# A two-layer conditioned attention kernel: a new order of all engines and PSUM banks, and two bias rows as a load of their own

## The edit

All step numbers and nearly all bank numbers are new. The diff below keeps the entries of the norms, of GpSimd and of the first products. The bias rows of q and v leave the loads of the weights and become one load `rows0`; the load of `wk0` goes ahead of that of `by_seq`; VectorE waits for its own earlier memset before `mask0`. No arithmetic instruction is added, dropped or resized.

```diff
 "pe":
-        x_t0=(7, 19, 22, 39),
-        k0=(12, 28, 33, 52),
-        q0=(18, 40, 41, 59),
-        v0=(26, 76, 94, 108),
+        x_t0=(7, 17, 29, 50),
+        k0=(11, 24, 37, 72),
+        q0=(18, 30, 45, 83),
+        v0=(31, 51, 98, 111),
...
 "dve":
-        b_norm=(97, 124, 137, 170),
-        c_norm=(146, 171, 189, 219),
+        b_norm=(99, 128, 140, 167),
+        c_norm=(149, 173, 187, 218),
...
-        z_norm=(5, 17, 20, 37),
+        z_norm=(5, 15, 25, 47),
...
-        e_norm=(279, 293, 304, 310),
+        e_norm=(275, 293, 305, 311),
...
 "pool":
-        v1_zero=(106,),
-        mask1=(31,),
-        v1=(193, 242, 249, 266),
-        heads=(0,),
-        z_rstd=(3, 13, 16, 24),
-        masks=(21,),
-        x_bias=(61, 125, 155, 179),
-        k0_norm=(47, 62, 80, 102),
-        q0=(42, 56, 71, 87),
-        b_rstd=(92, 119, 132, 160),
-        c_rstd=(138, 168, 184, 217),
-        bias_v1=(147, 225, 236, 255),
-        x1_bias=(172, 198, 220, 232),
-        e_rstd=(273, 286, 300, 306),
+        v1_zero=(95,),
+        mask1=(55,),
+        v1=(195, 223, 269, 277),
+        heads=(4,),
+        z_rstd=(2, 13, 19, 40),
+        masks=(14,),
+        x_bias=(46, 48, 68, 86),
+        k0_norm=(35, 65, 80, 106),
+        q0=(38, 71, 74, 109),
+        b_rstd=(89, 123, 135, 161),
+        c_rstd=(141, 169, 182, 214),
+        bias_v1=(114, 202, 228, 233),
+        x1_bias=(199, 239, 244, 285),
+        e_rstd=(266, 287, 300, 306),
...
-        wq0_sb, wv0_sb, wo0_sb = sb("wq0_sb", [P, WK_SIZE + D]), sb("wv0_sb", [P, WK_SIZE + D]), sb("wo0_sb", [P, WO_SIZE + 3 * D])
+        wq0_sb, wv0_sb, wo0_sb = sb("wq0_sb", [P, WK_SIZE]), sb("wv0_sb", [P, WK_SIZE]), sb("wo0_sb", [P, WO_SIZE + 3 * D])
+        rows0_sb = sb("rows0_sb", [P, 2 * D])
...
                 for _ in turn(step, start["mask0"]):
+                    settle()
                     dve.wait_ge(mask0_in, 16)
...
                 for t in turn(step, start["q0"]):
                     dve.wait_ge(q0_ps, t + 1)
                     if t == 0:
-                        dve.wait_ge(wq0_in, 16)
+                        dve.wait_ge(rows0_in, 16)
...
                 for t in turn(step, start["v0"]):
                     dve.wait_ge(v0_ps, t + 1)
                     if t == 0:
-                        dve.wait_ge(wv0_in, 16)
+                        dve.wait_ge(rows0_in, 16)
...
             act.dma_start(mask0_i[:, :], mask0.rearrange("s n -> (s n)").unsqueeze(0)).then_inc(mask0_in, 16)
+            act.dma_start(wk0_sb[:, :], wk0).then_inc(wk0_in, 16)
             act.dma_start(by_seq_sb[:, :], by_seq).then_inc(by_seq_in, 16)
-            act.dma_start(wk0_sb[:, :], wk0).then_inc(wk0_in, 16)
             act.dma_start(wq0_sb[:, :], wq0).then_inc(wq0_in, 16)
+            act.dma_start(rows0_sb[:, :], rows0).then_inc(rows0_in, 16)
             act.dma_start(wv0_sb[:, :], wv0).then_inc(wv0_in, 16)
             act.dma_start(wo0_sb[:, :], wo0).then_inc(wo0_in, 16)
```

More of the change, by code:

```diff
@@ L52 @@
     "pe": dict(
-        x_t0=(7, 19, 22, 39),
-        k0=(12, 28, 33, 52),
-        q0=(18, 40, 41, 59),
-        v0=(26, 76, 94, 108),
[L57 to L78, removed]
+        x_t0=(7, 17, 29, 50),
+        k0=(11, 24, 37, 72),
+        q0=(18, 30, 45, 83),
+        v0=(31, 51, 98, 111),
+        cond=(9,),
+        qk_t=(44, 79, 94, 120),
+        att0=(57, 92, 110, 138),
+        y0=(70, 103, 118, 147),
+        film0=(61,),
+        film_t0=(82,),
+        y_t0=(102, 130, 144, 171),
+        out0=(125, 153, 168, 197),
+        x_t1=(152, 178, 190, 220),
+        k1=(158, 185, 210, 242),
+        q1=(164, 192, 209, 243),
+        film1=(131,),
+        scores=(174, 203, 229, 256),
+        film_t1=(150,),
+        v1=(179, 205, 231, 259),
+        probs_t0=(221, 252, 257, 281),
+        probs_t1=(208, 226, 249, 272),
+        y1_0=(236, 260, 274, 290),
+        y1_1=(237, 261, 282, 291),
+        y_t1=(284, 295, 307, 312),
+        out1_0=(301, 308, 313, 317),
+        out1_1=(309, 314, 318, 320),
     ),
@@ L81 @@
         v1_ones=(157,),
-        b_norm=(97, 124, 137, 170),
-        c_norm=(146, 171, 189, 219),
-        z_stats=(1, 8, 11, 15),
-        mask0=(2,),
-        z_norm=(5, 17, 20, 37),
-        cond_silu=(6,),
[L88 to L115, removed]
-        e_norm=(279, 293, 304, 310),
-        out=(313, 317, 321, 322),
+        b_norm=(99, 128, 140, 167),
+        c_norm=(149, 173, 187, 218),
+        z_stats=(1, 10, 12, 36),
+        mask0=(0,),
+        z_norm=(5, 15, 25, 47),
+        cond_silu=(6,),
+        k0_max=(16, 33, 56, 85),
+        k0_shift=(21, 39, 62, 88),
+        k0_rec=(32, 52, 75, 104),
@@ new lines @@
+        att0_sums=(23, 54, 58, 96),
+        q0=(27, 49, 59, 101),
+        q0_max=(28, 63, 66, 105),
+        cond=(20,),
+        v0=(43, 69, 107, 136),
+        att0=(67, 97, 115, 143),
+        y0_rec=(73, 112, 124, 151),
+        y0=(77, 113, 126, 154),
+        b_stats=(81, 117, 129, 155),
+        b_mv=(84, 121, 132, 159),
+        film0=(90,),
+        silu0=(122, 146, 165, 191),
+        x1=(133, 162, 175, 206),
+        c_stats=(137, 163, 177, 211),
+        c_mv=(139, 166, 180, 212),
@@ L118 @@
+        k1=(170, 196, 224, 251),
+        scores0_max=(184, 207, 241, 267),
+        scores0=(189, 219, 246, 271),
+        film1=(200,),
+        scores1_max=(181, 213, 234, 262),
+        scores1=(194, 216, 238, 265),
+        y1_rec=(247, 273, 289, 297),
+        y1=(250, 278, 292, 299),
+        e_stats=(254, 280, 294, 302),
+        e_mv=(264, 283, 298, 304),
+        e_norm=(275, 293, 305, 311),
+        out=(315, 319, 321, 322),
     ),
     "act": dict(
-        v1=(188, 208, 246, 260),
@@ L121 @@
[L121 to L135, removed]
+        v1=(188, 217, 240, 270),
@@ new lines @@
+        x_t0=(8, 22, 34, 60),
+        cond=(3,),
+        k0_e=(26, 42, 64, 93),
+        q0_e=(41, 76, 91, 116),
+        qk_t=(53, 87, 100, 127),
+        film_row0=(78,),
+        film0=(108, 134, 148, 176),
+        tanh0=(119, 142, 160, 186),
+        x_t1=(156, 183, 201, 227),
+        q1=(172, 198, 225, 253),
+        film_row1=(145,),
+        probs0=(193, 235, 248, 276),
+        probs1=(204, 222, 245, 268),
+        probs_t0=(232, 258, 263, 286),
+        probs_t1=(215, 230, 255, 279),
@@ L136 @@
         silu_set=(288,),
-        film1=(297, 303, 311, 316),
+        film1=(296, 303, 310, 316),
     ),
     "pool": dict(
-        v1_zero=(106,),
-        mask1=(31,),
-        v1=(193, 242, 249, 266),
-        heads=(0,),
-        z_rstd=(3, 13, 16, 24),
-        masks=(21,),
-        x_bias=(61, 125, 155, 179),
-        k0_norm=(47, 62, 80, 102),
-        q0=(42, 56, 71, 87),
-        b_rstd=(92, 119, 132, 160),
-        c_rstd=(138, 168, 184, 217),
-        bias_v1=(147, 225, 236, 255),
@@ L158 @@
 BANK = {
[L159 to L183, removed]
+    "x_t0": (1, 4, 1, 6),
+    "k0": (7, 0, 7, 0),
+    "q0": (1, 3, 4, 4),
+    "v0": (2, 0, 2, 3),
+    "cond_t": (2,),
+    "qk_t": (5, 6, 3, 7),
+    "att0": (1, 6, 0, 2),
+    "y0": (4, 6, 5, 1),
+    "film0": (3,),
+    "film_t0": (2,),
+    "y_t0": (5, 1, 7, 1),
+    "out0": (2, 3, 4, 5),
+    "x_t1": (4, 4, 4, 7),
+    "k1": (6, 1, 5, 3),
+    "q1": (3, 3, 1, 6),
+    "film1": (0,),
+    "scores0": (2, 2, 1, 4),
+    "film_t1": (0,),
+    "scores1": (5, 6, 3, 6),
+    "v1": (7, 4, 7, 1),
+    "probs_t0": (0, 0, 3, 3),
+    "probs_t1": (0, 6, 1, 7),
+    "y1": (0, 2, 0, 2),
+    "y_t1": (7, 4, 7, 2),
+    "out1": (0, 1, 4, 5),
 }
@@ L199, in turn, with build @@
     return [t for t, start in enumerate(starts) if start == step]
-def build(nc, first, x_rest, by_seq, mask0, wk0, wq0, wv0, wo0, w1, film_w0, film_w1, out):
+def build(nc, first, x_rest, by_seq, mask0, wk0, wq0, rows0, wv0, wo0, w1, film_w0, film_w1, out):
     with ExitStack() as ctx:
@@ L246, in build @@
         wk = [by_block(wk0_sb[:, :]), by_block(w1_sb[:, 0:WK_SIZE])]
-        wq0_k, wv0_k = by_block(wq0_sb[:, 0:WK_SIZE]), by_block(wv0_sb[:, 0:WK_SIZE])
+        wq0_k, wv0_k = by_block(wq0_sb[:, :]), by_block(wv0_sb[:, :])
         wqv1 = by_block(w1_sb[:, WK_SIZE:WK_SIZE + WQV_SIZE])
         wo = [by_block(wo0_sb[:, 0:WO_SIZE]), by_block(w1_sb[:, WK_SIZE + WQV_SIZE:W1_SIZE])]
-        row_bc = {"bq0": wq0_sb[:, WK_SIZE:WK_SIZE + D], "bv0": wv0_sb[:, WK_SIZE:WK_SIZE + D],
+        row_bc = {"bq0": rows0_sb[:, 0:D], "bv0": rows0_sb[:, D:2 * D],
                   "bo0": wo0_sb[:, WO_SIZE:WO_SIZE + D], "bo1": wo0_sb[:, WO_SIZE + D:WO_SIZE + 2 * D],
@@ L296, in build @@
         y1_rec, y1 = sb("y1_rec", [P, TILES, 2, PAIRS]), sb("y1", [P, TILES, D])
-        first_in, x_rest_in, by_seq_in, mask0_in, mask1_rows_in, wk0_in, wq0_in, wv0_in, wo0_in, w1_in = (
-            sem(n) for n in ("first_in", "x_rest_in", "by_seq_in", "mask0_in", "mask1_rows_in", "wk0_in", "wq0_in", "wv0_in", "wo0_in", "w1_in"))
+        first_in, x_rest_in, by_seq_in, mask0_in, mask1_rows_in, wk0_in, wq0_in, rows0_in, wv0_in, wo0_in, w1_in = (
```

(6 more changed lines are left out.)

## What the kernel has to compute

```python
# layer 0: linear attention, masked keys
xn = layernorm(x) * scale + bias
q, k, v = xn @ Wq + bq, xn @ Wk + bk, xn @ Wv + bv
k = where(mask == 1, -inf, k); v = where(mask == 1, 0, v)
q = softmax(q, over the head's channels); k = softmax(k, over the tokens)
y = q @ (k^T @ v)                                  # by head
scale, shift = split(silu(emb) @ film_emb_W + film_emb_b)
x = x + silu(layernorm'(y) * (1 + scale) + shift) @ film_out_W + film_out_b
# layer 1: softmax attention, the same normalisation, film and residual around it
att = softmax(q @ k^T + (1 - mask) * -1e6, over the keys)
y = att @ v
x = x + silu(layernorm'(y) * (1 + scale) + shift) @ out_w + out_b
```

## Where the time went without the edit

| What | Value |
|---|---|
| span of the profiled core; the 8 cores | 70.2 us; 68.5 to 70.2 us |
| TensorE matmul busy | 63.2 us (90%) |
| VectorE busy | 52.1 us (74%) |
| ScalarE busy | 46.0 us (66%) |
| GpSimd busy | 37.6 us (54%) |
| the chain that ended last, by engine | PE 37%, DVE 29%, ACT 17%, issue 8%, ACTq 4%, POOL 1% |
| ScalarE idle ahead of `x_t` (L928), waiting for the transposition on PE (L380) | 7.5 us, the longest of the waits 4.5 us |
| load of wq with its bias rows, wv with its bias rows, issue to landing | 384 KB 7.3 us, 384 KB 8.3 us |

### One profiled run, no edit

One profiled execution on the slowest core, in us unless ns is written; L12 is line 12 of the kernel. 1 busy time (PEld: TensorE's weight loads), 2 busy tenths in 40 slices (PEclk: granted clock), 3 DMA queues, 4 the chain that ended last, 5 costly groups with the idle time before them and its releaser, 6 DMA issues.

```text
span 70.2 us, 2190 instructions; the slowest of 8 cores (68.5 to 70.2 us)
## 1 busy us (share of the span) xinstructions
PE 63.2 (90%) x812; PEld 52.1 (74%) x812; DVE 52.1 (74%) x155; ACT 46.0 (66%) x143; POOL 37.6 (54%) x81
## 2 busy tenths in 40 slices
PE   3997999999899999787999998999999999949940
PEld 3995998999649777335895996899798987938620
DVE  2253854957869979999899999598799788694240
ACT  0087003969929674398621799927989999999800
POOL 5640398653926496569548464029975673353000
PEclk9999999999999999999999999999999999999999
DMA  0899977999994000000000000000000000000224
GB/s 0 241 132 301 312 257 190 290 294 313 290 308 179 5 9 0 0 0 5 0 9 0 0 0 0 0 9 0 0 9 0 0 9 0 0 0 0 75 82 143
DMA packets 2091, 6.07 MB, mean 87 GB/s; under 512 B 409, under 2 KB 1049, under 8 KB 1698
## 3 DMA queue, kind: packets, MB, share of 16 engines
q1 hardware_dynamic: 1488, 4.23, 19.9%
q10 hardware_dynamic: 594, 1.72, 8.9%
HBM read 5.41 MB, written 0.52 MB: 85 GB/s over the span
## 4 chain that ended last, share of the span: by engine, by line
PE 37%; DVE 29%; ACT 17%; issue 8%; ACTq 4%; POOL 1%
PE psum L388 7%; PE psum L610 5%; PE psum L407 5%; PE psum L380 4%; ACT k_e L957 3%; DVE scores_max L785 3%; DVE xn L678 3%; DVE k_par L778 3%; ACT probs_t L1007 3%; DVE scores L790 3%; PE psum L398 3%; ACT probs L1000 2%; DVE yn L678 2%; PE psum L376 2%; ACT L1011 2%
## 5 line engine op out<-in xcount | busy, mean ns | idle before, releaser
L928 ACT ACTIVATE x_t<-psum,first_sb 128x128 f32<-128x128 f32 x16 | 6.4, 461 | 7.5 <-PE psum L380 7.5
L398 PE MATMUL psum<-x_t,w_sb 128*128 128x128 f32 x64 | 8.0, 278 | 0.0
L398 PEld LDWEIGHTS psum<-x_t,w_sb 128*128 128x128 f32 x64 | 7.6, 191 | 0.4 <-issue 0.2
L936 ACT ACTIVATE h<-psum,film 128x64 f32<-128x64 f32 x16 | 5.2, 407 | 2.0 <-PE psum L380 2.0
L902 POOL TENSOR_TENSOR v<-v,bias_v 128x512 f32<-128x512 f32 x4 | 4.8, 1190 | 2.9 <-ACT v L986 2.9
L785 DVE TENSOR_REDUCE scores_max<-psum 128x8 f32<-128x512 f32 x8 | 5.4, 681 | 0.9 <-PE psum L567 0.9
L432 PE MATMUL psum<-ones_bf 128*128 128x128 bf16 x42 | 4.7, 313 | 1.1 <-DVE ones_bf L664 1.1
L1007 ACT COPY probs_t<-psum 128x512 f32<-128x512 f32 x8 | 4.3, 587 | 2.1 <-PE psum L579 2.1
L986 ACT ACTIVATE v<-psum,first_sb 64x128 f32<-64x128 f32 x16 | 5.0, 364 | 0.5 <-PE psum L546 0.5
L790 DVE TENSOR_TENSOR scores<-psum,scores_max 128x512 f32<-128x512 f32 x8 | 5.3, 679 | 0.0
L610 PE MATMUL psum<-w_sb,h_silu 128*128 128x256 f32 x16 | 4.3, 391 | 1.1 <-ACT h_silu L1020 1.0
(11 more groups left out here) (129 smaller groups left out, 164.8 us busy)
## 6 DMA issues: line engine op xcount, KB each, us to landing
film_w_sb<-in_film_w SPq DMA_DIRECT2D x2, 1024.0 KB, 10.0
w_sb<-in_w SPq DMA_DIRECT2D x1, 1024.0 KB, 10.8
wo_sb<-in_wo ACTq DMA_DIRECT2D x1, 640.0 KB, 9.4
x_rest_sb<-in_x_rest SPq DMA_DIRECT2D x1, 384.0 KB, 6.0
wq_sb<-in_wq ACTq DMA_DIRECT2D x1, 384.0 KB, 7.3
wv_sb<-in_wv ACTq DMA_DIRECT2D x1, 384.0 KB, 8.3
out<-x_rest_sb SPq DMA_DIRECT2D x3, 128.0 KB, 1.8
wk_sb<-in_wk ACTq DMA_DIRECT2D x1, 256.0 KB, 6.1
```

What stands on the lines that cost most here:

```text
L398: mm = pe.matmul(dst[:, c], weights[:, k, c], x_t[:, k, :], start=(k == 0), stop=(k == HALVES - 1))
L928: act.activation(x_t[:, t, half, :], ps[:, half * P:(half + 1) * P], ACT.Identity, bias=column(f"norm_bias{layer}", half), scale=column(f" ...
```

## Forecast, written ahead of the run

No engine bounds the whole kernel; the chain of waits spends 37% on TensorE and 29% on VectorE. Of 1.5 us from three norms two thirds were kept: 71.5 - 1.0 = 70.5 us, range 69.2 to 72.0 us.

## On the chip

Run time went up by 9.1%.

The changed kernel takes 77.81 us (median of 10 runs, 77.44 to 78.29) against 71.53 us for the kernel before in the same session: a ratio of 1.0905, with a 95% interval of 1.0858 to 1.0953. It is slower by 9%. In some executions, of the kernel before too, some cores show mean granted clocks of 0.9 and less, so ratios leave these and other long executions out, medians keep them in, and where too few were left only times are given. The profiled execution took 78.11 us, its span on the slowest core 76.3 us.

The account below looks back on a forecast made before the run.

Parts of the forecast that it names:

- all three norms on the chain fall back to 0.4 us: Layer norms on VectorE, about 28 to 38 us: freed of long GpSimd operations, the chain loses 0.4 + 0.7 + 0.4 = 1.5 us.
- The forecast's own rival, 72.5 us: Memset of v, 1.91 us, holds the first b norm: 1.5 us come back, half the gain stays; slower by over 1%: 0.21.
- Feeding ScalarE earlier: Second tile transposed ahead of the first q product, where ScalarE waited 4.5 us; counted for little, as TensorE has work either way.

## Looking back

### Why the prediction was wrong

Forecast were 70.5 us, faster than the 71.5 us of before; measured were 77.8 us, slower by 9%. The main cause is in a part of the change that the forecast passed over, the loads: a small load that ScalarE and then TensorE need first was issued behind a large one, which alone costs 4.3 us in the kernel before. The rest is the mechanism that the forecast had seen, applied to too few operations.

- **The order of the loads was not costed at all.** The forecast reckoned that the longest chain of waits loses 1.5 us when three layer norms on VectorE, held beside long GpSimd operations, fall back to 0.4 us, and kept 1.0 us of it. The step that failed is to take this as the whole account: the change also puts the 18 KB load `by_seq` behind the 256 KB load `wk0`, and the forecast put that at nothing, without a reason. On the slowest core `by_seq` landed 6.65 us after its issue, and ScalarE's first operation on it began at 8.46 instead of 5.22 us. ScalarE does that before it hands TensorE the first transposed tile, and TensorE's next work needs the result too, so TensorE idled for 3.8 us, and then ran at half the granted clock (0.50, 1.2 GHz) for 6 us. The swap of these two issues in the kernel before, with nothing else changed, cost 4.3 us (75.84 against 71.57 us); turning it back in the changed kernel brought the ratio to the kernel before from 1.0905 to 1.042 (1.030 to 1.053), the median from 77.81 to 75.83 us. With 30 throw-away matmuls in the wait the slowest core kept its clock at the start and the ratio was 1.0715 instead of 1.0905: of a hit core's loss about 2 us were clock.
- **The bias rows' own load wasn't costed either.** The forecast says nothing of the seventh issue on ScalarE's queue. It takes 0.44 us of ScalarE ahead of its first work, and with `by_seq` first again the last issue behind it took up to 1.68 us (0.45 to 0.72 us with six), so ScalarE's function table was loaded at up to 5.24 us instead of 3.5 to 3.8 us. Giving the bias rows back to the weights' loads too brought the median from 75.83 to 73.99 us and the ratio from 1.042 to 1.030; the intervals of the two ratios (1.030 to 1.053 and 1.023 to 1.037) overlap, so the size of this part, between 1 and 2 us, is loose. The Trainium skill says (DMA: Bandwidth & Descriptors, "Issuing engines are not separate DMA queues") that the issuing engine's time is usually small beside the transfer. Here it is the issue, not the transfer, that ScalarE's first work stood behind, and the 0.5 to 1.7 us counted.
- **That all three norms on the chain fall back to 0.4 us held.** The b norms and the first three c norms take 0.38 to 0.41 us in the changed kernel; before, norms of 0.81, 1.08 and 0.82 us were on the chain. The forecast named a GpSimd neighbour for two of them; the third, at 36.97 us, had one too, an addition of 0.80 us that started at 36.83 us.
- **The forecast's own rival, 72.5 us, named the right cause and the wrong victim.** It feared that GpSimd's memset of v would hold the first b norm on VectorE and cost 1.5 us. That norm took 0.4 us; the memset (1.90 us) held the operation in front of it, the preparation of the first film on 128x4 elements, which went from 0.19 to 1.93 us on the slowest core and to 1.9 to 2.1 us on all. The forecast read the hold off the line of the norms alone and didn't ask which other VectorE operations are of the same kind. Two more were caught: the second film's, 1.05 instead of 0.16 us beside a bias of v, and the last c norm, 1.27 instead of 0.81 us beside an addition to v. With all loads as before the new order took 73.99 us (ratio 1.030); with the memset moved to the start, where GpSimd idled, 72.20 us (0.9996, 0.993 to 1.006); with GpSimd's other two operations held back as well until VectorE was through, 70.44 us (0.982, 0.975 to 0.989). So the three holds account for all that the new order itself lost, and more (4.8% of the time of before, 3.4 us). With the memset left in place TensorE idled 1.3 to 1.6 us behind it on all cores, and on one of the eight it then had a granted clock of 0.50. That 70.44 us lies at the forecast's 70.5 us is luck: that kernel has its loads put back and three holds taken out, and the 1.6 us of the next point are in it, which the forecast put at little.
- **Feeding ScalarE earlier was put at little, and that was probably too low.** The change transposes the second tile ahead of the first q product. With all loads as before, the first attention product came 1.6 us earlier than before (median over the cores 16.2 against 17.8 us). No run takes this one step out of the new order, so how much of the 1.6 us is its own isn't shown.

In sum, in ratios to the kernel before: 1.0905 as changed, 1.042 with `by_seq` first, 1.030 with all loads as before, 1.000 without the memset's hold, 0.982 without the other two. What the change was described as doing, keeping long GpSimd operations off the norms, it did for all but one; it left them on the two film operations.

Open: with none of the three holds left the new order is still longer at the end. From the last c norm to ScalarE's table for silu it takes 14.1 us (43.61 to 57.67 on core 3), in the kernel before 12.5 us (47.65 to 60.12). No run took that apart. Nor was it tried why the last of seven issues takes longer than the last of six.

### What to carry to other kernels

When a change reorders, cost every line of the diff that touches what the first operations wait for: a swap of two load issues is one line and cost 4.3 us here, four times the gain of 1.0 us that was forecast for the rest. When one operation is seen to stretch beside a long neighbour, look for every operation of the same kind on that engine, down to 128x4 elements, and for every long neighbour, a memset too, before saying that a new order is free of it. To move a long operation off one victim, find a stretch where its own engine idles and nothing waits for that engine next: at GpSimd's step 1 the same memset was harmless, at step 6 it stood ahead of a reciprocal root, the first attention product came 2.2 us later (medians 18.4 and 16.2 us), and nothing was won (74.16 us at the least, against 73.19 to 74.17 us with the memset where the change had put it). Look at every core and not at the slowest alone: with one and the same program the cores of one execution took 71.1 to 76.3 us.

### What the runs showed of the hardware

- A VectorE tensor_scalar on 128x4 elements, 0.16 to 0.21 us alone, took 1.9 to 2.1 us beside a GpSimd memset of 128x2176 (1.90 us) on all 8 cores, and 1.05 us beside a GpSimd tensor_tensor of 128x512 (1.06 us); one on 128x256 elements, 0.41 us alone, took 1.27 us beside one of 1.17 us. So in these cases the neighbour's length set the time and not the held operation's size, and a memset, which reads nothing, holds as well.
- An 18 KB load issued 0.4 us behind one of 256 KB from the same engine landed 3.91 us after its issue on one core and 6.65 us after it on another, in one execution, and was first used at 5.76 to 8.46 us; issued first, it held nobody up. The slowest core sets the time, so a wait that varies by core costs its worst case.
- TensorE's granted clock fell to 0.50 after an idle stretch at the start (busy for 0.08 us between 6 and 8 us and 0.14 us between 8 and 10 us), but also in the middle of the kernel, behind a wait of 1.6 us for VectorE (0.67 us busy in 2 us, then 0.50). Of the eight cores with that wait only this one lost its clock; the others were busy for 0.41 to 0.80 us in the same 2 us and kept 1.00.
- The record of the granted clock can miss a slow stretch: 8 matmuls that took 1.06 us on one core took 1.91 us on the slowest core of the kernel before and 1.92 us on core 7 of the changed one, both recorded at 1.00, as on cores recorded at 0.50.
